# One maximum a segment and group by a backward scan, and denominators in the layout of the values, in the attention layer of a four-layer graph network

### What does this kernel compute?

```python
q, kk, vv = (_typed_proj(x, W, b, node_type).reshape(n, H, DK) for W, b in ...)   # k masked matmuls and a bias each
qe, ke, ve = q[edge_dst], kk[edge_src], vv[edge_src]
# k_rel, msg: ke and ve times a 16x16 matrix of the edge's type, per head
att = jnp.sum(qe * k_rel, axis=-1) * pri_e / SQRT_DK
seg_max = jax.ops.segment_max(att, edge_dst, num_segments=n)
att_exp = jnp.exp(att - seg_max[edge_dst])
denom = jax.ops.segment_sum(att_exp, edge_dst, num_segments=n)
alpha = att_exp / (denom[edge_dst] + 1e-16)
aggr = jax.ops.segment_sum(alpha[:, :, None] * msg, edge_dst, num_segments=n).reshape(n, HID)
h_new = _typed_proj(jax.nn.gelu(aggr, approximate=False), W_upd, b_upd, node_type)
# then h_new + x, a layer norm with gain and shift by node type, and a residual sum
```

### What does the change do?

The scan of the maximum still runs forward over the group; a second scan runs it backward, so that all edges of a segment inside the group share one maximum. Within a group the gates of both sums are then plain 0 or 1, loaded from memory for 128 partitions, and a rescale factor is left only for the column carried in from the group before. Its exponential is one more column of the 512. The denominators are summed over the weights that were already spread to 128 partitions, ScalarE adds 1e-16, and VectorE inverts them as 128x512. The four transposes of the denominators and the four of the inverted ones go away. The places of the stages are new in this layer on all engines.

```diff
@@ SyncE: loads of the gates
             def load_gate2(g):
                 need(sp, E2["den"], g - 3)
                 need(sp, E2["ein"], g - 3)
-                sp.dma_start(gateh[:, g % 3], gates[:, g * G:(g + 1) * G].partition_broadcast(H)).then_inc(gate_2.sem(g), 16)
+                sp.dma_start(gateh[:, g % 3], gates[1, g * G:(g + 1) * G + 1].partition_broadcast(H)).then_inc(gate_2.sem(g), 16)
+                need(sp, E2["agg"], g - 3)
+                sp.dma_start(gate2[:, g % 3], gates[0, g * G:(g + 1) * G].partition_broadcast(P)).then_inc(gate_2.sem(g), 16)
...
-            sweep(NGE, [(1, 0, load_types), (1, 0.667, load_gate2), (1, 1.736, load_x2e)])
+            sweep(NGE, [(1, 0, load_gate2), (1, 1.621, load_types), (1, 2.335, load_x2e)])
@@ GpSimd: the order of gathers and scatters
-            sweep(NGE, [(1, 0, gather_src2), (1, 0.398, gather_dst2), (1, 4.053, scatter_rec), (1, 4.825, scatter_x3)])
+            sweep(NGE, [(1, 0, gather_src2), (1, 0.074, gather_dst2), (1, 0.548, scatter_rec), (1, 5.24, scatter_x3)])
@@ VectorE
             def l2_max(g):
                 b = g % 2
-                restart = gateh[:, g % 3, 1, :]
+                restart = gateh[:, g % 3, 0:G]
+                behind = gateh[:, g % 3, G:0:-1]
                 landed(dve, gate_2, g)
                 need(dve, E2["att"], g)
                 need(dve, E2["eo"], g - 1)
                 att = bank[0:H, 7, :]
-                own.step(nc.vector.tensor_copy(mx[:, b, 0:1], mx[:, 1 - b, G:G + 1]))
-                own.step(nc.vector.tensor_tensor_scan(out=mx[:, b, 1:G + 1], data0=restart, data1=att,
-                                                      initial=mx[:, b, 0:1], op0=ALU.add, op1=ALU.max))
-                nc.vector.tensor_tensor(out=ein[:, 0, :], in0=att, in1=mx[:, b, 1:G + 1], op=ALU.subtract)
-                own.step(nc.vector.tensor_tensor(out=ein[:, 1, :], in0=mx[:, b, 0:G], in1=mx[:, b, 1:G + 1],
-                                                 op=ALU.subtract))
-                nc.vector.tensor_tensor(out=ein[:, 1, :], in0=ein[:, 1, :], in1=restart, op=ALU.add).then_inc(E2["ein"].sem, 1)
+                own.step(nc.vector.tensor_tensor_scan(out=mx[:, b], data0=restart, data1=att,
+                                                      initial=mx[:, 1 - b, G - 1:G], op0=ALU.add, op1=ALU.max))
+                own.step(nc.vector.tensor_tensor_scan(out=mb[:, ::-1], data0=behind, data1=mx[:, b, ::-1],
+                                                      initial=NEVER, op0=ALU.add, op1=ALU.max))
+                nc.vector.scalar_tensor_tensor(out=ein[:, G:G + 1], in0=mx[:, 1 - b, G - 1:G], scalar=restart[:, 0:1],
+                                               in1=mb[:, 0:1], op0=ALU.add, op1=ALU.subtract)
+                nc.vector.tensor_tensor(out=ein[:, 0:G], in0=att, in1=mb[:], op=ALU.subtract).then_inc(E2["ein"].sem, 1)

             def l2_den(g):
                 b = g % 2
-                need(dve, E2["eo"], g)
-                need(dve, E2["dent"], g - 2)
+                need(dve, E2["ac"], g)
+                need(dve, E2["c"], g)
+                need(dve, E2["rb"], g - 2)
                 need(dve, E2["den"], g - 1)
-                nc.vector.tensor_tensor_scan(out=den[:, b, :], data0=eo[:, 1, :], data1=eo[:, 0, :],
-                                             initial=den[:, 1 - b, G - 1:G], op0=ALU.mult, op1=ALU.add).then_inc(E2["den"].sem, 1)
+                own.step(nc.vector.tensor_tensor(out=den_in[:], in0=den[:, 1 - b, G - 1:G], in1=bank[:, 1, 0:1], op=ALU.mult))
+                nc.vector.tensor_tensor_scan(out=den[:, b, :], data0=gate2[:, g % 3], data1=aS[:],
+                                             initial=den_in[:], op0=ALU.mult, op1=ALU.add).then_inc(E2["den"].sem, 1)

             def l2_rden(g):
-                need(dve, E2["dent"], g)
-                need(dve, E2["rb"], g - 1)
-                own.step(nc.vector.tensor_scalar(rr[:], bank[:, 6, 0:T * H].rearrange("p (t h) -> p t h", t=T),
-                                                 1e-16, None, ALU.add))
-                nc.vector.reciprocal(rr[:], rr[:]).then_inc(E2["rden"].sem, 1)
+                need(dve, E2["rb"], g)
+                nc.vector.reciprocal(rd[:], dg[:]).then_inc(E2["rden"].sem, 1)

             def l2_va(g):
                 need(dve, E2["ac"], g)
...
             def l2_agg(g):
                 b = g % 2
                 need(dve, E2["va"], g)
                 need(dve, E2["c"], g)
-                nc.vector.tensor_tensor_scan(out=agg2[:, b, :], data0=bank[:, 1, :], data1=vA[:],
-                                             initial=agg2[:, 1 - b, G - 1:G], op0=ALU.mult, op1=ALU.add).then_inc(E2["agg"].sem, 1)
+                own.step(nc.vector.tensor_tensor(out=agg_in[:], in0=agg2[:, 1 - b, G - 1:G], in1=bank[:, 1, 0:1], op=ALU.mult))
+                nc.vector.tensor_tensor_scan(out=agg2[:, b, :], data0=gate2[:, g % 3], data1=vA[:],
+                                             initial=agg_in[:], op0=ALU.mult, op1=ALU.add).then_inc(E2["agg"].sem, 1)

             def l2_divide(g):
                 need(dve, E2["agg"], g)
-                need(dve, E2["r"], g)
+                need(dve, E2["rden"], g)
                 need(dve, E2["g"], g - 1)
-                nc.vector.tensor_tensor(out=nrm[:], in0=bank[:, 7, :], in1=agg2[:, g % 2, :], op=ALU.mult).then_inc(E2["nrm"].sem, 1)
+                nc.vector.tensor_tensor(out=nrm[:], in0=rd[:], in1=agg2[:, g % 2, :], op=ALU.mult).then_inc(E2["nrm"].sem, 1)
...
-            sweep(NGE, [(1, 0, l2_mask_src), (1, 0.21, l2_mask_dst), (1, 0.339, l2_mask_k), (1, 0.62, l2_mask_v),
-                        (1, 0.896, l2_prod), (1, 1.034, l2_max), (1, 1.16, l2_den), (1, 1.37, l2_rden),
-                        (1, 1.586, l2_va), (1, 1.599, l2_agg), (1, 1.707, l2_divide), (1, 1.91, l2_mask_upd),
-                        (1, 2.046, l2_sum), (1, 2.321, l2_shift3), (1, 2.87, l2_rows)])
+            sweep(NGE, [(1, 0, l2_mask_src), (1, 0.108, l2_mask_dst), (1, 0.326, l2_mask_k), (1, 0.526, l2_prod),
+                        (1, 0.804, l2_mask_v), (1, 0.981, l2_max), (1, 1.125, l2_va), (1, 1.283, l2_den),
+                        (1, 1.318, l2_agg), (1, 1.349, l2_rden), (1, 1.517, l2_divide), (1, 1.699, l2_mask_upd),
+                        (1, 2.001, l2_sum), (1, 2.325, l2_shift3), (1, 2.644, l2_rows)])
@@ ScalarE
             def l2_exp(g):
                 need(act, E2["ein"], g)
+                need(act, E2["a"], g - 1)
                 need(act, E2["c"], g - 1)
-                need(act, E2["den"], g - 1)
                 copy(eo[:], ein[:], E2["eo"], ACT.Exp)

             def l2_weights(g):
                 need(act, E2["va"], g - 1)
                 copy(aS[:], bank[:, 0, :], E2["ac"])

-            def l2_spread_rden(g):
-                need(act, E2["rden"], g)
-                need(act, E2["r"], g - 1)
-                copy(rb[:], rr[:, :, :].unsqueeze(3).to_broadcast([P, T, H, DK]), E2["rb"])
+            def l2_guard(g):
+                need(act, E2["den"], g)
+                need(act, E2["rden"], g - 1)
+                copy(dg[:], den[:, g % 2, :], E2["rb"], ACT.Identity, bias=guard[:, 0:1])
...
-            sweep(NGE, [(1, 0, l2_copy_s), (1, 0.079, l2_copy_d), (1, 0.276, l2_copy_v), (1, 0.338, l2_copy_k),
-                        (1, 0.617, l2_query), (1, 1.038, l2_exp), (1, 1.408, l2_weights), (1, 1.463, l2_spread_rden),
-                        (1, 1.663, l2_gelu), (1, 1.89, l2_gain), (1, 2.317, l2_std3), (1, 2.487, l2_norm3),
-                        (1, 2.952, l2_twice)])
+            sweep(NGE, [(1, 0, l2_copy_s), (1, 0.013, l2_copy_d), (1, 0.674, l2_copy_k), (1, 0.817, l2_query),
+                        (1, 0.952, l2_copy_v), (1, 1.013, l2_exp), (1, 1.103, l2_weights), (1, 1.759, l2_guard),
+                        (1, 1.928, l2_gelu), (1, 2.545, l2_gain), (1, 2.596, l2_std3), (1, 2.77, l2_norm3),
+                        (1, 3.547, l2_twice)])
@@ TensorE
             def turn_d(g):
                 landed(pe, dst2, g)
+                need(pe, E2["den"], g - 2)
                 need(pe, E2["agg"], g - 2)
                 transposes(bank[:, 1, :], hd2[:, g % 5], E2["d"])
...
             def l2_att(g):
                 need(pe, E2["prod"], g)
-                need(pe, E2["nrm"], g - 1)
+                need(pe, E2["ein"], g - 1)
                 nc.tensor.matmul(bank[0:H, 7, :], head[:], prod[:], start=True, stop=True).then_inc(E2["att"].sem, 1)

             def spread_a(g):
                 need(pe, E2["eo"], g)
                 need(pe, E2["cs"], min(g + 1, NGE - 1))
-                nc.tensor.matmul(bank[:, 0, :], headT[:], eo[:, 0, :], start=True, stop=True).then_inc(E2["a"].sem, 1)
+                nc.tensor.matmul(bank[:, 0, :], headT[:], eo[:, 0:G], start=True, stop=True).then_inc(E2["a"].sem, 1)

             def spread_c(g):
                 need(pe, E2["eo"], g)
                 need(pe, E2["cd"], min(g + 1, NGE - 1))
```

(55 more changed lines are left out.)

### Where does the old version spend its time?

How to read it: one execution, slowest core, us unless ns; L and a number is a source line. 1 busy time by engine, 2 the same in 40 slices (tenths; PEclk the granted TensorE clock), 3 DMA queues, 4 the chain that set the end, 5 groups by cost and what they waited for, 6 DMA issues and landing times. The chain is left out here.

```text
span 3692.1 us, 53945 instructions
## 1 busy us (share of the span) xinstructions
PE 2917.4 (79%) x12508; PEld 1672.8 (45%) x12508; DVE 2834.2 (77%) x10375; ACT 2070.3 (56%) x4359; POOL 2474.3 (67%) x2377
## 2 busy tenths in 40 slices
PE   6888888555568888869999999999999456556554
PEld 4666665222235555534455455544544233334333
DVE  8899998999989999967777777777777465555554
ACT  4677777555545555535555555554555455555553
POOL 7666664444457777765777777766774677777775
PEclk8999999898889999979999999999999566665665
DMA  6777776887779999962222222222221222222221
GB/s 187 239 244 234 248 250 217 264 274 263 265 233 320 330 332 334 338 217 59 75 82 72 82 85 90 75 83 88 75 89 51 46 47 48 47 47 47 47 48 33
DMA packets 479665, 572.61 MB, mean 155 GB/s; under 512 B 152871, under 2 KB 260767, under 8 KB 479351
## 3 DMA queue, kind: packets, MB, share of 16 engines
q1 hardware_dynamic: 400951, 432.74, 36.7%
q0 software_dynamic: 78400, 136.45, 12.8%
HBM read 327.51 MB, written 259.65 MB: 159 GB/s over the span
## 5 line engine op out<-in xcount | busy, mean ns | idle before, releaser
L537 POOL DMA_INDIRECT arena<-mem_h,idx x588 | 641.6, 1091 | 207.8 <-issue 177.4
L1137 ACT ACTIVATE arena<-bank 128x512 f32<-128x512 f32 (+3 forms) x686 | 385.7, 577 | 548.1 <-PE bank L1352 250.4
L543 POOL DMA_INDIRECT mem_h<-arena,sidx x392 | 399.9, 1020 | 340.6 <-DMA arena<-mem_h1e 172.7
L537 POOL DMA_INDIRECT arena<-in_xt,idx x392 | 399.1, 1018 | 191.6 <-issue 114.7
L1352 PE MATMUL bank<-ident,arena 128*128 128x128 f32 x1764 | 325.2, 315 | 250.8 <-ACT arena L1307 215.0
L537 POOL DMA_INDIRECT arena<-out_x,arena x392 | 395.0, 1008 | 125.1 <-issue 123.6
L907 DVE SCALAR_TENSOR_TENSOR arena<-arena 128x512 f32<-128x512 f32 (+1 forms) x490 | 315.1, 685 | 203.8 <-ACT arena L1137 203.8
L1352 PEld LDWEIGHTS bank<-ident,arena 128*128 128x128 f32 x1764 | 233.3, 160 | 389.6 <-ACT arena L1307 247.0
L1362 PE MATMUL bank<-W,arena 128*128 128x128 f32 x1960 | 400.3, 316 | 0.0
L543 POOL DMA_INDIRECT out_x<-arena,sidx x196 | 214.9, 1097 | 207.4 <-ACT arena L1137 159.7
L1362 PEld LDWEIGHTS bank<-W,arena 128*128 128x128 f32 x1960 | 312.2, 216 | 51.6 <-issue 50.8
(11 more groups left out here) (240 smaller groups left out, 7089.0 us busy)
## 6 DMA issues: line engine op xcount, KB each, us to landing
mem_h<-arena SPq DMA_DIRECT2D x196, 256.0 KB, 4.8
arena<-mem_x2n SPq DMA_DIRECT2D x196, 256.0 KB, 4.3
out_x<-arena SPq DMA_DIRECT2D x196, 256.0 KB
arena<-in_x SPq DMA_DIRECT2D x98, 256.0 KB
arena<-mem_gates SPq DMA_DIRECT2D x98, 256.0 KB
mem_x2n<-arena SPq DMA_DIRECT2D x98, 256.0 KB
arena<-mem_h1e SPq DMA_DIRECT2D x98, 256.0 KB, 4.4
mem_h2n<-arena SPq DMA_DIRECT2D x98, 256.0 KB, 3.9
```

The costliest lines, as they stand in the source:

```text
L537: pool.indirect_dma_start(out=dst[:, t, :], out_offset=None, in_=table, in_offset=bass.IndirectOffsetOnAxis(ap=index[:, t:t + 1], axis=0), ...
L543: pool.indirect_dma_start(out=table, out_offset=bass.IndirectOffsetOnAxis(ap=index[:, t:t + 1], axis=0), in_=src[:, t, :], in_offset=None, ...
L1137: nc.scalar.activation(dst, src, func, **kw).then_inc(done.sem, 1)
```

### How fast was the old version?

| | before |
|---|---|
| median of 3 runs | 3696.41 us (3693.56 to 3698.29) |
| the profiled execution's own time | 3693.97 us |
| its span, first to last instruction | 3692.1 us |
| mean granted TensorE clock | 0.869 of full speed |
| TensorE (PE) busy | 2917.4 us (79%) |
| VectorE (DVE) busy | 2834.2 us (77%) |
| ScalarE (ACT) busy | 2070.3 us (56%) |
| GpSimd (POOL) busy | 2474.3 us (67%) |

### What was expected?

TensorE was taken to bound the third layer at 25.0 us a group; less TensorE work, with some stalls, gives 23.5 to 23.8 us, 1.2 to 1.5 less. Over 49 groups that is about 66 us: 3630 us, range 3585 to 3700.

### Faster or slower?

New time over old: 0.976, so faster.

| | before | after |
|---|---|---|
| median | 3697.35 us (3693.56 to 3707.07, 4 runs) | 3612.56 us (3606.36 to 3615.23, 4 runs) |
| ratio | | 0.976, 95% interval 0.9744 to 0.9776 |
| the profiled execution's own time | 3693.97 us | 3614.07 us |
| its span | 3692.1 us | 3612.3 us |

The kernel became 84.8 us faster. The period of the third layer can be read from the first and the last of its 49 inversions. The first fence is the kernel before, the second the changed one; each row gives count, shortest, median and longest duration in ns, and the first and last start in us.

The account below looks back on a forecast made before the run.

Parts of the forecast that it names:

- TensorE sets the period before: Third layer, 49 groups: TensorE busy 299.68 of 300 us sets 25.0 us a group; VectorE has 6.1 us of slack.
- 2.1 us of TensorE's work a group go: Third layer: removed transposes and most of the 512-column factor spread save TensorE about 2.3 us, counted as 2.1 for overlap.
- TensorE then needs 22.9 us: Third layer: after the removal TensorE would need about 22.9 us a group, from 25.0 before.
- VectorE pays 3.1 us and ends at 22.0 us, and this is nearly free: Third layer: second scan and 512-column inversion, less dropped operations, add net 3.1 us to VectorE, 18.9 to 22.0 us a group.
- On top come stalls of 0.6 to 0.9 us, in which VectorE and TensorE hold each other: Third layer: both engines end near 22 to 23 us and stall on each other at times, giving 23.5 to 23.8 us.
- The strongest way to the other side: Third layer: VectorE becomes the bound, keeping most of its waits; 26 us a group, 3745 us; chance of slower 0.15.

### Why was the prediction right?

The forecast was 3630 us with 3585 to 3700 as the range. The time came to 3612.56 us, from 3697.35 us (ratio 0.976, interval 0.9744 to 0.9776). The main cause is the work taken from TensorE. With that work put back as filler, and VectorE, ScalarE and GpSimd left as in the changed kernel, the time went to 3735.87 us. That is above the kernel before because TensorE's clock was lower (0.95 of full speed against 0.98); in TensorE time at full speed the two agree, at about 24 us a group. The new places of the stages and the other engines' new work therefore gain nothing by themselves. Whether the new arithmetic would have gained as much in the old places was not run.

The account of one group's period in this layer, read from the first and last inversions, the granted clocks and the runs, is:

| | us a group |
|---|---|
| kernel before, period | 24.67 |
| of that lost at half clock (granted clock 0.98) | about 0.5 |
| removed TensorE work, at full clock (24.2 - 22.15) | 2.0 |
| TensorE's work in the changed kernel (period with GpSimd relieved, clock 1.00) | 22.15 |
| added again, most of it by GpSimd | about 0.85 |
| changed kernel, period | 23.00 |

In the changed kernel TensorE waited 21.7 of 900 us, 0.55 us a group, always for VectorE at the masks behind the step that waits for GpSimd's scatter. The rest of the 0.85 us is in the main the changed kernel's own clock of 0.99, some 0.2 to 0.3 us.

- *TensorE sets the period before.* Right: it was busy 899.00 of 900 us, and its missing work is the gain.
- *2.1 us of TensorE's work a group go.* Right: 2.0 us.
- *TensorE then needs 22.9 us.* Too high by 0.75. The period before was put at 25.0 us from 20 groups in 500 us and is 24.67; and the sum took all of it for work, where about 0.5 us was time lost at half clock.
- *VectorE pays 3.1 us and ends at 22.0 us, and this is nearly free.* Right in kind. The inversion of 512 columns took 3.35 us, where 3.4 were estimated; VectorE was busy 828.72 of 900 us, which is 21.2 us a group. Cutting the inversion to 32 columns left the time at 3607.17 us, so VectorE's price is off the path.
- *On top come stalls of 0.6 to 0.9 us, in which VectorE and TensorE hold each other.* The amount was right (0.85), the reason was not, so this term came out by luck. With four of GpSimd's 16 transfers a group moved out of the loop, the period fell from 23.00 to 22.15 us. (With all 16 in the loop and a filler of 128-row matmuls on TensorE it was 22.78 us, so GpSimd's part varies by some 0.2 us between runs.) The prediction had not looked at GpSimd: its busy share of 72% left out the 0.30 us gap before each transfer. With the gaps, the kernel before already used 812 of 900 us (644 busy, 168 of gaps), or 22.3 us of each 24.67.
- *The strongest way to the other side, VectorE as the bound at 26 us with its waits kept.* It did not come. VectorE waited 138 of 900 us for ScalarE at its masks before (us in total, times, longest us):

```profile
DVE arena L907 <- ACT arena L1137: 138.0, 109, 2.7
```

After the change it waited only 12 of 900 us for ScalarE in all. With TensorE's removed work put back, in the new places, 113 us of the same wait came back: it is slack behind TensorE, not a cost of VectorE's own.

The size was 66 us against 84.8. The term that was mis-sized is TensorE's floor, 22.9 us where 22.15 were measured; 0.33 us of that cancels, as the period before was put too high by as much, and the other 0.4 us, times 49, is about the 19 us that were missed.

### What carries over to other kernels?

When one engine is busy throughout, taking work from it pays until the next engine's floor, so list the floor of every engine first, GpSimd's by the spacing of its starts and not by its busy share. Work moved to an engine with slack can be free even if it is longer than what it replaces: here 2.8 us more VectorE time a group bought 2.0 us of TensorE. Watch the granted clock too: a matmul of 8 rows and 512 columns that was put into TensorE's order took 0.75 us a group by its own length, and the clock that came with it (0.96) took about 0.95 us of the 23.83 us period. A matmul of 128 rows and about the same length brought no such loss; rows and data were not told apart.

### What did the runs show of the hardware that was not expected?

TensorE's clock fell to half while it had no recorded pause. With 2.4 us of matmuls on 8 or 9 rows in a row it stood at 0.96 on average and the kernel took 3653.88 us; with the same time filled by matmuls on 128 rows (1.7 us on few rows) it stood at 1.00 and the kernel took 3605.56 us. The two fillers also differ in their data, so the rows are a candidate for the cause and not a proven one. Two readings speak against a plain rule: in the run with the clock of 0.96 it fell 27 times in 49 groups that all have the same matmuls, and the kernel before, with its transposes of the denominators between the two spreads, has 2.7 us on 8 rows in the group that was read and yet a higher clock, 0.98. The cause stays open. The Trainium skill, "TensorE: Matmul & The Clock Gate", section "What's actually happening", says that the clock has two levels, which follow how busy the engine has been. These traces agree with the two levels (1.00 and 0.50 in windows of 1 us). As for how busy, the profile counts TensorE busy 900.00 of 900 us in both of these runs, and their clocks differ.
